# Gated cross-attention with an adapted layer: the inverse deviation moves behind the last product, and two more products are built from float32r parts

## The diff under test

Four things are changed together.

- Second normalisation: the rows are only centred (x minus mean, by VectorE for tile 0, by ScalarE for tiles 1 to 3) before the transpose. GpSimd's power for the inverse deviation is done for tiles 0 to 2 in one instruction and for tile 3 in another, and the deviation is applied by the last addition, which becomes PSUM * rstd + x.
- Projection and the queries of group 0: three float32r products in place of one fp32 product. Parts of wproj and of o_sb are made by ScalarE (high), VectorE and GpSimd (low); wproj is loaded ahead of wv.
- Adapted layer: tile 0 is one fp32 product a block (4 in place of 12), with adapter[0] itself. Tiles 1 to 3 stay in parts, in the order high-high, low-high, high-low.
- Order and engines around them: the additions of the projection's bias to x move from GpSimd to VectorE; adapters 3 and 4 change places, the sixth is scaled in halves, and the DMA that adds writes into adapter[0]; the projection products come after the last sums; the first warm-up of TensorE is 14 products and 8 more after the first half of x.

```diff
-WARM_UP = 20
+WARM_UP, WARM_UP_X = 14, 8
 BLOCK = 32
+CENTRED_BY_ACT = (1, 2, 3)
...
+            sp.dma_start(bias_p[:], bproj.partition_broadcast(P)).then_inc(bias_in, 16)
+            sp.dma_start(wp_sb[:], wproj).then_inc(wp_in, 16)
             sp.dma_start(wv_sb[:], wv).then_inc(wv_in, 16)
-            sp.dma_start(bias_p[:], bproj.partition_broadcast(P)).then_inc(bias_in, 16)
-            sp.wait_ge(w_in[4], 16)
-            sp.dma_start(wp_sb[:], wproj).then_inc(wp_in, 16)
...
+                if n < T:
+                    pool.wait_ge(rstd_ready, n + 1)
+                    nc.gpsimd.tensor_scalar(shift[:, n:n + 1], mean_var[:, n, 0:1], rstd[:, n:n + 1], -1.0,
+                                            ALU.mult, ALU.mult).then_inc(shift_ready, 1)
...
-                if k < 3 + T:
-                    nc.gpsimd.tensor_tensor(x_sb[:, k - 3, :], x_sb[:, k - 3, :], bias_p[:], ALU.add).then_inc(res_ready, 1)
                 pool.wait_ge(w_in[k - 3], 16)
                 load_adapter(k)
-            for n, k in enumerate((4, 6)):
-                pool.wait_ge(scaled, 3 + n)
-                for i in range(2):
-                    if n:
-                        pool.wait_ge(pool_mixed, 2 * n - 1 + i)
-                    nc.gpsimd.tensor_tensor(adapter[5][:, columns_of(i)], adapter[5][:, columns_of(i)],
-                                            adapter[k][:, columns_of(i)], ALU.add).then_inc(pool_mixed, 1)
-            pool.wait_ge(scaled, 5)
+            def low_outputs(g):
+                pool.wait_ge(o_hi_ready, g + 1)
+                nc.gpsimd.tensor_tensor(o_lo[:, g, :], o_sb[:, g, :], o_hi[:, g, :].bitcast(F32), ALU.subtract).then_inc(o_lo_ready, 1)
+            def add_scaled(k, i):
+                pool.wait_ge(scaled, 3 if k == 5 else 6 + i)
+                if k == 6:
+                    pool.wait_ge(pool_mixed, 1 + i)
+                nc.gpsimd.tensor_tensor(adapter[3][:, columns_of(i)], adapter[3][:, columns_of(i)],
+                                        adapter[k][:, columns_of(i)], ALU.add).then_inc(pool_mixed, 1)
+            add_scaled(5, 0)
+            add_scaled(5, 1)
+            low_outputs(0)
             for i in range(2):
...
+            def invert_deviations_h(n, tiles):
+                pool.wait_ge(var_ready, T + n + 1)
+                nc.gpsimd.tensor_tensor(rstd[:, tiles], var_eps[:, tiles], minus_half[:].to_broadcast([P, tiles.stop - tiles.start]),
+                                        ALU.pow).then_inc(rstd_ready, 1)
+            pool.wait_ge(w_lo_ready, 2)
             add_adapter_bias(0)
-            invert_deviation(T + 2)
             add_adapter_bias(1)
-            invert_deviation(T + 3)
+            invert_deviations_h(0, slice(T, T + 3))
             add_adapter_bias(2)
+            invert_deviations_h(1, slice(T + 3, T + 4))
             add_adapter_bias(3)
...
+            def centre(t):
+                act.wait_ge(mean_ready, 1 + CENTRED_BY_ACT.index(t))
+                nc.scalar.activation(probs[0][:, t, :], x_sb[:, t, :], ACT.Identity, bias=shift[:, T + t:T + t + 1],
+                                     scale=1.0).then_inc(h_ready, 1)
...
+            def high_projection(i):
+                act.wait_ge(wp_in, 16)
+                nc.scalar.copy(wp_hi[:, 2 * i:2 * i + 2, :], wp_sb[:, 2 * i:2 * i + 2, :]).then_inc(wp_hi_ready, 1)
+            def high_outputs(g):
+                act.wait_ge(o_ready, g + 1)
+                nc.scalar.copy(o_hi[:, g, :], o_sb[:, g, :]).then_inc(o_hi_ready, 1)
+            high_projection(0)
...
+            def scale_half(k, i):
+                act.wait_ge(w_in[k], 16)
+                nc.scalar.activation(adapter[k][:, columns_of(i)], adapter[k][:, columns_of(i)], ACT.Copy,
+                                     scale=mix[:, k:k + 1]).then_inc(scaled, 1)
+            high_outputs(0)
+            scale_half(7, 0)
+            scale_half(7, 1)
+            high_outputs(1)
+            high_outputs(2)
+            high_outputs(3)
+            scale_half(6, 0)
...
-                nc.scalar.copy(ht_hi[:, t % 3, :, :], four(HT_BANK[t])).then_inc(ht_hi_ready, 1)
-            for i in range(2):
+                nc.scalar.copy(four(probs[1][:, 0, :]) if t == 0 else ht_hi[:, t - 1, :, :], four(HT_BANK[t])).then_inc(ht_hi_ready, 1)
+            def high_weights(i):
                 act.wait_ge(w_ready, i + 1)
                 nc.scalar.copy(w_hi[:, columns_of(i)], adapter[0][:, columns_of(i)]).then_inc(w_hi_ready, 1)
-            normalise(T, h_ready)
             keep_ht(0)
+            high_weights(0)
+            high_weights(1)
             for t in range(1, T):
-                normalise(T + t, h_ready)
+                if t in CENTRED_BY_ACT:
+                    centre(t)
                 keep_ht(t)
...
+            def low_xt(t):
+                dve.wait_ge(xt_hi_ready, t + 1)
+                nc.vector.tensor_tensor(xt_lo[:, :, tile(t)], four(XT_BANK[t]), xt_hi[:, :, tile(t)].bitcast(F32),
                                         ALU.subtract).then_inc(xt_lo_ready, 1)
...
             def add_x1(t):
                 dve.wait_ge(proj_mm, t + 1)
                 dve.wait_ge(res_ready, t + 1)
                 nc.vector.tensor_tensor(x_sb[:, t, :], PROJ_BANK[t], x_sb[:, t, :], ALU.add).then_inc(x1_ready, 1)
+            def statistics_h(t):
+                n = T + t
                 dve.wait_ge(x1_ready, t + 1)
-                statistics(T + t)
+                nc.vector.bn_stats(bn[:, n, :], x_sb[:, t, :]).then_inc(stat, 1)
+                dve.wait_ge(stat, 2 * n + 1)
+                nc.vector.bn_aggr(mean_var[:, n, :], bn[:, n, :]).then_inc(stat, 1)
+                dve.wait_ge(stat, 2 * n + 2)
+                if t in CENTRED_BY_ACT:
+                    nc.vector.tensor_scalar(shift[:, n:n + 1], mean_var[:, n, 0:1], -1.0, None, ALU.mult).then_inc(mean_ready, 1)
+                else:
+                    nc.vector.tensor_scalar(probs[0][:, t, :], x_sb[:, t, :], mean_var[:, n, 0:1], None,
+                                            ALU.subtract).then_inc(h_ready, 1)
+            def variances_h(tiles):
+                nc.vector.tensor_scalar(var_eps[:, tiles], mean_var[:, tiles, 1], EPS, None, ALU.add).then_inc(var_ready, 1)
...
+            normalise(2)
+            low_xt(0)
+            normalise(3)
+            low_xt(1)
+            dve.wait_ge(wq0_hi_ready, 1)
+            nc.vector.tensor_tensor(wq0_lo[:], wq0, wq0_hi[:].bitcast(F32), ALU.subtract).then_inc(wq0_lo_ready, 1)
+            low_xt(2)
+            low_xt(3)
...
+            def low_projection(i):
+                dve.wait_ge(wp_hi_ready, i + 1)
+                nc.vector.tensor_tensor(wp_lo[:, 2 * i:2 * i + 2, :], wp_sb[:, 2 * i:2 * i + 2, :],
+                                        wp_hi[:, 2 * i:2 * i + 2, :].bitcast(F32), ALU.subtract).then_inc(wp_lo_ready, 1)
+            low_projection(0)
+            dve.wait_ge(bias_p_ready, 1)
+            dve.wait_ge(xn_a, 2)
+            dve.wait_ge(xn_v, 2)
+            for t in range(T):
+                nc.vector.tensor_tensor(x_sb[:, t, :], x_sb[:, t, :], bias_p[:], ALU.add).then_inc(res_ready, 1)
             quarter_maxima(1)
             maxima(1)
+            low_projection(1)
...
+            nc.vector.tensor_tensor(o_lo[:, 3, :], o_sb[:, 3, :], o_hi[:, 3, :].bitcast(F32), ALU.subtract).then_inc(o_3_lo_ready, 1)
+            def add_output(n):
+                t, columns = OUT_PARTS[n]
+                dve.wait_ge(ffn_mm, n + 1)
+                dve.wait_ge(x1b_ready, t + 1)
+                dve.wait_ge(rstd_ready, T + 1 + t // 3)
+                nc.vector.scalar_tensor_tensor(out=x_sb[:, t, columns], in0=FFN_BANK[n][:, columns], scalar=rstd[:, T + t:T + t + 1],
+                                               in1=x_sb[:, t, columns], op0=ALU.mult, op1=ALU.add).then_inc(out_ready, 1)
+            add_x1(0)
+            statistics_h(0)
+            add_x1(1)
             add_pool_sum(0)
             add_pool_sum(1)
-            add_x1(0)
-            add_x1(1)
+            statistics_h(1)
             low_weights(0)
+            add_x1(2)
+            statistics_h(2)
+            variances_h(slice(T, T + 3))
+            low_ht(1)
             low_weights(1)
-            low_ht(0)
-            add_x1(2)
             add_x1(3)
-            low_ht(1)
-            for n, (t, columns) in enumerate(OUT_PARTS):
-                if n in (1, 2):
-                    low_ht(n + 1)
-                dve.wait_ge(ffn_mm, n + 1)
-                dve.wait_ge(x1b_ready, t + 1)
-                nc.vector.tensor_tensor(x_sb[:, t, columns], FFN_BANK[n][:, columns], x_sb[:, t, columns],
-                                        ALU.add).then_inc(out_ready, 1)
...
+            def queries_0(i, products):
+                for product in products:
+                    if product == 0:
+                        pe.wait_ge(xt_hi_ready, 2 * i + 2)
+                        pe.wait_ge(wq0_hi_ready, 1)
+                        if i:
```

(163 more changed lines are left out.)

122 lines of the change are left out of this document (61 added, 61 removed).

## What the kernel has to compute

```
x = x + tanh(g0) * (attention(layernorm(x), context, mask) @ Wproj + bproj)
x = x + tanh(g1) * (einsum('k,kod,bsd->bso', weights, W[ids], layernorm(x)) + weights @ b[ids])

layernorm(x) = (x - mean) / sqrt(var + 1e-5)
attention: 16 heads of 32, 128 context rows, softmax with one more score of zero, masked scores out
x (2, 2048, 512), context (2, 128, 512), W (32, 512, 512), ids (8)
```

## Baseline

| what | value |
|---|---|
| time, median of 3 runs | 87.18 us (86.21 to 89.38) |
| the profiled execution's own time | 86.64 us |
| its span on the slowest core (core 0) | 84.8 us (cores 83.0 to 84.8) |
| TensorE busy | 76.5 us, 90% of the span |
| VectorE busy | 60.3 us, 71% |
| ScalarE busy | 36.8 us, 43% |
| GpSimd busy | 41.4 us, 49% |
| DMA traffic | 16.49 MB, mean 194 GB/s |
| TensorE busy in 50 to 82 us | nearly without a gap |

### One profiled run, no edit

One profiled execution on the slowest core, in us unless ns is written; L12 is line 12 of the kernel. 1 busy time (PEld: TensorE's weight loads), 2 busy tenths in 40 slices (PEclk: granted clock), 3 DMA queues, 4 the chain that ended last, 5 costly groups with the idle time before them and its releaser, 6 DMA issues.

```text
span 84.8 us, 1081 instructions; the slowest of 8 cores (83.0 to 84.8 us)
## 1 busy us (share of the span) xinstructions
PE 76.5 (90%) x386; PEld 45.6 (54%) x386; DVE 60.3 (71%) x96; ACT 36.8 (43%) x48; POOL 41.4 (49%) x49
## 2 busy tenths in 40 slices
PE   3999399879999999997999599999999899999970
PEld 2786278637774766475523113234444358778860
DVE  2008879568750879997999799997579999942640
ACT  4100754660279227537797839500323452460100
POOL 2006770578809848522005999970002594976000
PEclk9999999999999999999999999999999999999999
DMA  0998999999999989999999800049900000033041
GB/s 6 212 256 231 312 325 299 330 344 243 267 301 328 313 313 367 317 332 390 321 297 321 332 15 0 0 93 191 211 0 0 0 0 0 8 124 121 7 185 62
DMA packets 3493, 16.49 MB, mean 194 GB/s; under 512 B 408, under 2 KB 792, under 8 KB 2080
## 3 DMA queue, kind: packets, MB, share of 16 engines
q0 software_dynamic: 1472, 9.45, 37.0%
q1 hardware_dynamic: 1872, 6.82, 26.1%
q10 hardware_dynamic: 144, 0.15, 0.6%
HBM read 14.32 MB, written 1.05 MB: 181 GB/s over the span
## 4 chain that ended last, share of the span: by engine, by line
DMA 42%; PE 34%; POOL 8%; ACT 5%; issue 4%; DVE 3%; SPq 1%; POOLq 0%
DMA adapter<-in_ffn_w,w_index 27%; DMA second_sb<-in_second 15%; PE sc L671 9%; PE b L787 7%; PE sc L787 7%; POOL adapter L210 4%; PE b L671 4%; ACT adapter L309 2%; POOL x_sb L250 2%; PE b L547 1%; PE b L644 1%; PE sc L657 1%; ACT xt L323 1%; PE sc L644 1%; POOL b_rows L234 1%
## 5 line engine op out<-in xcount | busy, mean ns | idle before, releaser
L260 POOL TENSOR_TENSOR adapter<-adapter 128x1024 f32<-128x1024 f32 x4 | 9.4, 2366 | 6.9 <-ACT adapter L309 6.9
L413 DVE TRANSPOSE_TENSOR_REDUCE quarter_max<-sc 128x64 f32<-128x2048 f32 x4 | 9.3, 2314 | 4.7 <-PE sc L614 4.7
L210 POOL DMA_INDIRECT adapter<-in_ffn_w,w_index x7 | 7.7, 1100 | 8.2 <-DMA adapter<-in_ffn_w,w_index 4.6
L216 POOL TENSOR_TENSOR rstd<-var_eps,minus_half 128x1 f32<-128x1 f32 x8 | 5.6, 696 | 10.8 <-DVE var_eps L395 10.7
L391 DVE BATCH_NORM_STATS2 bn<-x_sb 128x6 f32<-128x512 f32 x8 | 5.5, 692 | 5.5 <-DMA x_sb<-in_x 5.4
L309 ACT ACTIVATE adapter<-adapter,mix 128x2048 f32<-128x2048 f32 x4 | 8.0, 2006 | 2.6 <-DMA adapter<-in_ffn_w,w_index 2.6
L451 DVE SCALAR_TENSOR_TENSOR adapter<-adapter,mix 128x1024 f32<-128x1024 f32 x6 | 9.0, 1552 | 0.0
L680 PE MATMUL b<-shift_row 128*128 128x512 f32 x20 | 7.0, 525 | 1.4 <-DVE shift_row L479 1.4
L671 PE MATMUL sc<-wp_sb,o_sb 128*128 128x512 f32 x16 | 7.6, 605 | 0.0
L671 PE MATMUL b<-wp_sb,o_sb 128*128 128x512 f32 x16 | 7.4, 592 | 0.0
L680 PEld LDWEIGHTS b<-shift_row 128*128 128x128 f32 x20 | 5.3, 271 | 2.7 <-DVE shift_row L479 1.4
(11 more groups left out here) (112 smaller groups left out, 154.5 us busy)
## 6 DMA issues: line engine op xcount, KB each, us to landing
x_sb<-in_x SPq DMA_DIRECT2D x2, 512.0 KB, 6.8
second_sb<-in_second SPq DMA_DIRECT2D x1, 1024.0 KB, 12.5
wv_sb<-in_wv SPq DMA_DIRECT2D x1, 1024.0 KB, 15.3
wp_sb<-in_wproj SPq DMA_DIRECT2D x1, 1024.0 KB, 11.1
adapter<-xn POOLq DMA_DIRECT2D x2, 512.0 KB, 5.6
first_sb<-in_first SPq DMA_DIRECT2D x1, 768.0 KB, 10.0
out<-x_sb SPq DMA_DIRECT2D x3, 256.0 KB, 2.1
third_sb<-in_third SPq DMA_DIRECT2D x1, 512.0 KB, 13.4
```

The lines of the kernel that those rows point to most:

```text
L210: nc.gpsimd.indirect_dma_start(out=adapter[k], out_offset=None, in_=ffn_w, in_offset=bass.IndirectOffsetOnAxis(ap=w_index[:, k:k + 1], axi ...
L216: nc.gpsimd.tensor_tensor(rstd[:, n:n + 1], var_eps[:, n:n + 1], minus_half[:], ALU.pow).then_inc(rstd_ready, 1)
L260: nc.gpsimd.tensor_tensor(adapter[5][:, columns_of(i)], adapter[5][:, columns_of(i)], adapter[k][:, columns_of(i)], ALU.add).then_inc(pool ...
L413: nc.vector.tensor_reduce(quarter_max[:, :, 0:TB], sc[:].rearrange("p h (b i) -> p h b i", i=BLOCK), AX.X, ALU.max, apply_transpose=True). ...
```

## Forecast, written ahead of the run

TensorE, nearly gapless from about 50 to 82 us, sets the end: 0.7 - 2.8 - 0.7 - 0.3 = -3.1 us, less 0.6 to 0.8 us for VectorE, from 86.64 us gives 84.2, stated as 84.4 us, range 82.4 to 86.6 us.

## On the chip

The kernel now needs 3.1% less time.

The changed kernel took 83.97 us (median of 4 runs, 83.77 to 84.29). The ratio to the kernel before is 0.969, with a 95% interval of 0.965 to 0.974: faster by 3.1%. The kernel before had a median of 88.28 us in 4 runs (86.21 to 89.40); the ratio is taken over undisturbed runs alone, so it answers to some 86.6 us before and not to 88.28 us.

The account below looks back on a forecast made before the run.

Parts of the forecast that it names:

- Projection, 2.8 us less: 16 projection products on TensorE, three float32r products for each fp32 one: from 13.7 to 10.9 us, 2.8 us less.
- First queries, 0.7 us less: Eight half-width fp32 products for the first queries, ahead of the first scores: should give back some 0.7 us.
- First adapted tile, 0.7 us more: Adapted tile 0 on TensorE: 12 products of 0.23 us become 4 of 0.86 us, 0.7 us more.
- Chain of the inverse deviation, 0.3 us: Power, shift and scaled copy leave the second normalisation's chain; TensorE waited only 0.3 us for it, so 0.3 us less.
- VectorE holds the second adapted tile by 1 to 1.5 us and delays the second group's maxima by 0.5 us: VectorE's added work delays attention before those maxima by about 0.5 us and, near 65 to 73 us, that tile by 1 to 1.5 us.
- 6 to 7 us of new work: VectorE, busy 60.3 us before, gets four bias additions and low parts of wproj, one output group and first query weights.
- given back 0.6 to 0.8 us for VectorE: VectorE's delays partly overlap, so 0.6 to 0.8 us of the 3.1 us saved was expected to be lost again.

## Afterwards

### Why the prediction was right

The forecast was 84.4 us and faster; measured were 83.97 us and a ratio of 0.969. The main cause of the faster time is the projection from three float32r products in place of one fp32 product: 0.68 us against 0.86 us, sixteen times. With the projection alone put back to fp32 the kernel took 90.19 us, a ratio to the kernel before of 0.996, where the changed kernel took 87.50 us, ratio 0.964, on another chip. But it gains only because the other parts keep TensorE fed: with the projection from parts and without the deferred deviation, the fp32 tile and the new first queries the ratio was 1.061.

- **Projection, 2.8 us less.** Right. The stretch from the first scores to the first adapted product fell by some 3.6 us (3.2 us by the starts of the rows, and the first float32r row of the kernel before starts 0.4 us early); 0.4 us of it is the wait for the old chain and 0.23 us a product that moved behind the fp32 tile, which leaves some 3.0 us. With fp32 products again, one core's projection stage grew by 4.1 us: 2.8 us by the products' full-clock prices and about 1.6 us by a granted clock of 0.81; small gaps of the changed kernel there take a little off. The Trainium skill, in "FP8 and Floating Point Precision", section "TensorE Precision Notes", says that true FP32 goes through the array in four passes; the traces agree, 0.86 / 0.23 = 3.7, so three float32r products come out ahead of one fp32 product.
- **First queries, 0.7 us less.** Right in mechanism, somewhat small: from the first statistics of x to the first scores the medians are 11.48 us before and 10.47 us after. With these queries alone put back it was 11.37 us, so 0.9 us is theirs.
- **First adapted tile, 0.7 us more.** Right as a price, but it left out what the tile is for. The fp32 tile takes 3.51 us and the tile in parts 3.27 us by its rows, of which 0.4 us belongs to the projection before it: 0.6 us more. What the step left out was larger: with the tile in parts again the kernel took 91.38 us, 3.9 us more (about 3 us on cores at full clock), because TensorE waited 1.7 us for the high weights and 2.6 us for the low ones.
- **Chain of the inverse deviation, 0.3 us.** About right for the kernel before: its trace has a median wait of 0.46 us, and the deferral alone gave a ratio of 0.997, which these runs cannot tell from 1. As one term of a sum it was misleading. In the changed kernel TensorE reaches the first transposes 3.7 us sooner, counted from the first statistics of x. With the deviation put back ahead of them the kernel took 90.25 us, 2.75 us more: TensorE waited 2.27 us for the tile, and 1.92 us of that was one short GpSimd instruction that stood still beside VectorE's adapter additions, which the new order puts there.
- **VectorE holds the second adapted tile by 1 to 1.5 us and delays the second group's maxima by 0.5 us.** This is the step that failed. VectorE's busy time rose by 3.9 us, where 6 to 7 us of new work were counted and the work taken from it was not. The low weights ended 0.5 us before TensorE took them. From first to second scores the medians are 8.55 and 8.59 us; only two of eight cores lost some 0.5 us, in one of them visibly while ScalarE waited for wproj. In its place TensorE waited 0.74 us for ScalarE's high part of tile 1, whose transposes stand behind the fp32 tile, and lost about 0.3 us at tile 3, whose low part stands behind output additions that wait for GpSimd's power. These two waits, the 0.24 us by which the rows of the fp32 tile are longer and the moved product make up 1.5 of the 1.61 us that the adapted stage is longer. The forecast had given back 0.6 to 0.8 us for VectorE, and 1.04 us went to these waits: the total came out close partly by luck.

What is shown is that each of projection, deferral and fp32 tile costs 2.7 to 3.9 us when undone alone on chips with a lower clock, and the last two about 3 us on cores at full clock. For the projection at full clock there is the price of its products and the stage on the first chip, and no run. Since the changed kernel was not run on the chip of the four single undoings, these differences in time carry the difference of the two chips (0.2 us in the kernel before). The DMA and the order of the adapter's additions changed as well; they were not tried alone.

### What to carry to other kernels

Where one engine has no gap, price a change by its start-to-start spacing, then ask for every producer behind it whether it can deliver that much sooner: a saving of 3 us turned into a loss of 6% when three producers (the normalised tile, the high and the low weights) stayed where they were. A factor per row that a product carries through linearly can wait until the last addition, and a first tile that needs no prepared parts covers the preparation for the rest. Keep short GpSimd instructions off a chain while VectorE adds two large SBUF tensors, or look whether those additions can stand elsewhere before the chain is rebuilt.

### What the runs showed of the hardware

- A GpSimd instruction on one column took 0.27 us alone and 2.19 us beside two VectorE additions of two SBUF tensors each, and ended 0.05 us after the second: it got no turn between the two. The Trainium skill, in "SBUF — State Buffer", section "SBUF: two separate sides", says that VectorE and GpSimd share a port pair that one of them holds for a whole instruction while the other is blocked; the trace agrees.
- Most of TensorE's long waits were followed by a lower clock. After waits of 1.7 and 2.6 us the granted clock averaged 0.66 over the next 5 us, with 0.50 from 71 to 74 us, the 1.2 GHz level; after one of 2.27 us it averaged 0.73 over 66 to 70 us. On cores 4 to 6 of that second run, which waited 1.8 us, it was 0.91 to 0.92 over the same window. After the 0.74 us gap of the changed kernel it stayed at 1.00 on cores 0 to 3 of both chips where that kernel was profiled.
- On the two later chips the clock also fell to 0.81 without any wait. In the two profiled kernels with an fp32 projection it did so on cores 0 to 3 with the fp32 products, for over 10 us, while the changed kernel kept 1.00 on these cores. But an fp32 projection is not needed for it: on cores 4 and 5 of the changed kernel it was 0.81 to 0.82 from 24 to 36 us, and 0.81 from 62 to 66 us, among the float32r products of the projection. What brings it on stays open. The kernel before, of which no trace was taken there, had 0.97 or less on every core over its whole span; on the first chip it kept 1.00 from 50 to 80 us on core 0. So the change may be worth more on a chip that does this: the ratio of the medians is 0.964 against 0.969, a difference that is not sure, and on cores 0 to 3 the median spans differ by 4.5 us where they differ by some 2.7 us on the first chip.
